# The down projection of the first 128 tokens of a group is put inside the gate/up loop of a transformer block

### Which function is being tuned?

```python
def _qmatmul(x, w_int8, scale):
    y = jnp.einsum('bsh,ho->bso', x, w_int8.astype(x.dtype))
    return y * scale

def _L0_ffn_ref(x, w_gate, w_up, w_down, s_gate, s_up, s_down):   # HIDDEN 2048, INTER 8192
    gate = jax.nn.silu(_qmatmul(x, w_gate, s_gate))
    up = _qmatmul(x, w_up, s_up)
    fuse = gate * up
    return _qmatmul(fuse, w_down, s_down)

x = L0_attn_x                                                     # (4, 2048, 2048) float32
x = x + _L0_attn_ref(_layernorm(x), Wq, Wk, Wv, memory, memory_norm, memory_weight)
x = x + _L0_ffn_ref(_layernorm(x), w_gate, w_up, w_down, s_gate, s_up, s_down)
```

### What does the change do?

In each group the down projection of the first 128 tokens (`emit_down0`) is issued inside the gate/up loop, two iterations behind: after the matmuls of iteration `it` come the four matmuls of down tile `it - 2`, whose load goes to one of the two `wdb` buffers. The second 128 tokens keep the separate loop of 64 tiles and six buffers. The layer norm of the second group is issued ahead of the second-half loop of the first group, before the evacuation of the first 128 tokens, and no longer at the start of its own group. The numbers of loads and matmuls are unchanged.

```diff
--- before.py
+++ after.py
@@ -626,7 +626,8 @@
 
             carry_tsg = t_comb_done_t
             carry_tsu = t_comb_done_t
-            for grp in range(2):
+
+            def emit_ln2(grp, war_ln2_tok):
                 t_ln2 = None
                 for st2 in range(2):
                     loc = grp * 2 + st2
@@ -634,9 +635,35 @@
                     tap = emit_ln(x1[:, loc, :], sl,
                                   [tv_stt[(15, loc)]], war_lnst2[sl])
                     tvl = emit_tr16(sl, lambda c, st2=st2: ln2_fm[:, c, st2 * 128:(st2 + 1) * 128],
-                                    tap, war_ln2)
+                                    tap, war_ln2_tok)
                     war_lnst2[sl] = tvl
                     t_ln2 = tvl
+                return t_ln2
+
+            t_ln2_next = emit_ln2(0, war_ln2)
+            dbanks = [pC, pD, pE, pF]
+            for grp in range(2):
+                t_ln2 = t_ln2_next
+                ttdn0 = {}
+                loc0 = grp * 2
+
+                def emit_down0(ic, grp=grp):
+                    sl = ic % 2
+                    buf = wdb[sl]
+                    t_wd = P.do("g", lambda e, ic=ic, buf=buf: e.dma_start(
+                        out=buf[:], in_=wd_d[ic * 128:(ic + 1) * 128, :]),
+                        waits=[ttdn0.get(ic - 2), war_wd[sl] if ic < 2 else None],
+                        stream="wd%d" % sl)
+                    for dch in range(4):
+                        ttdn0[ic] = P.do("t", lambda e, ic=ic, buf=buf, dch=dch: e.matmul(
+                            dbanks[dch][0:128, 0:512],
+                            A_fu[:, ic, 0:128],
+                            buf[:, dch * 512:(dch + 1) * 512],
+                            start=(ic == 0), stop=(ic == 63)),
+                            waits=([t_wd, tv_f[ic], war_downbanks[dch]]
+                                   if ic == 0 else ([t_wd, tv_f[ic]] if dch == 0 else [])),
+                            inc=(dch == 3))
+
                 ts_g = {}
                 ts_u = {}
                 tt_g = {}
@@ -687,52 +714,69 @@
                                t_comb_done_t if it < 2 else None],
                         relax=True, inc=True)
                     war_gup[wb] = tv_f[it]
+                    if it >= 2:
+                        emit_down0(it - 2)
+                emit_down0(62)
+                emit_down0(63)
                 t_fuse_all = tv_f[63]
                 carry_tsg = ts_g[63]
                 carry_tsu = ts_u[63]
-                dbanks = [pC, pD, pE, pF]
+                if grp == 0:
+                    t_ln2_next = emit_ln2(1, tt_u[63])
+                loc = grp * 2
+                t_last_dn = ttdn0[63]
+                tvy = None
+                for dch in range(4):
+                    tvd2 = P.do("v", lambda e, dch=dch: e.tensor_tensor(
+                        dtmp, dbanks[dch][0:128, 0:512],
+                        sdb[:, dch * 512:(dch + 1) * 512], ALU.mult),
+                        waits=[t_last_dn, t_sdb], inc=True)
+                    tvy = P.do("v", lambda e, loc=loc, dch=dch: e.tensor_add(
+                        x1[:, loc, dch * 512:(dch + 1) * 512],
+                        x1[:, loc, dch * 512:(dch + 1) * 512], dtmp), inc=True)
+                    war_downbanks[dch] = tvy
+                t_y[loc] = P.do("y", lambda e, p=p, loc=loc: e.dma_start(
+                    out=y_d[p * 512 + loc * 128: p * 512 + (loc + 1) * 128, :],
+                    in_=x1[:, loc, :]), waits=[tvy], stream="o%d" % loc)
                 wd_slots = [wdb[0], wdb[1], wub_flat[0], wub_flat[1],
                             wgb_flat[0], wgb_flat[1]]
-                war_wd4 = [war_wd[0], war_wd[1], tt_u[62], tt_u[63],
+                war_wd6 = [ttdn0[62], ttdn0[63], tt_u[62], tt_u[63],
                            tt_g[62], tt_g[63]]
-                for st2 in range(2):
-                    loc = grp * 2 + st2
-                    ttdn = {}
-                    for ic in range(64):
-                        sl = ic % 6
-                        buf = wd_slots[sl]
-                        t_wd = P.do("g", lambda e, ic=ic, buf=buf: e.dma_start(
-                            out=buf[:], in_=wd_d[ic * 128:(ic + 1) * 128, :]),
-                            waits=[ttdn.get(ic - 6), war_wd4[sl] if ic < 6 else None],
-                            stream="wd%d" % sl)
-                        for dch in range(4):
-                            ttdn[ic] = P.do("t", lambda e, ic=ic, buf=buf, dch=dch, st2=st2: e.matmul(
-                                dbanks[dch][0:128, 0:512],
-                                A_fu[:, ic, st2 * 128:(st2 + 1) * 128],
-                                buf[:, dch * 512:(dch + 1) * 512],
-                                start=(ic == 0), stop=(ic == 63)),
-                                waits=([t_wd, t_fuse_all, war_downbanks[dch]]
-                                       if ic == 0 else ([t_wd] if dch == 0 else [])),
-                                inc=(dch == 3))
-                    war_wd4 = [ttdn[60], ttdn[61], ttdn[62], ttdn[63],
-                               ttdn[58], ttdn[59]]
-                    t_last_dn = ttdn[63]
-                    tvy = None
+                loc = grp * 2 + 1
+                ttdn = {}
+                for ic in range(64):
+                    sl = ic % 6
+                    buf = wd_slots[sl]
+                    t_wd = P.do("g", lambda e, ic=ic, buf=buf: e.dma_start(
+                        out=buf[:], in_=wd_d[ic * 128:(ic + 1) * 128, :]),
+                        waits=[ttdn.get(ic - 6), war_wd6[sl] if ic < 6 else None],
+                        stream="wd%d" % sl)
                     for dch in range(4):
-                        tvd2 = P.do("v", lambda e, dch=dch: e.tensor_tensor(
-                            dtmp, dbanks[dch][0:128, 0:512],
-                            sdb[:, dch * 512:(dch + 1) * 512], ALU.mult),
-                            waits=[t_last_dn, t_sdb], inc=True)
-                        tvy = P.do("v", lambda e, loc=loc, dch=dch: e.tensor_add(
-                            x1[:, loc, dch * 512:(dch + 1) * 512],
-                            x1[:, loc, dch * 512:(dch + 1) * 512], dtmp), inc=True)
-                        war_downbanks[dch] = tvy
-                    t_y[loc] = P.do("y", lambda e, p=p, loc=loc: e.dma_start(
-                        out=y_d[p * 512 + loc * 128: p * 512 + (loc + 1) * 128, :],
-                        in_=x1[:, loc, :]), waits=[tvy], stream="o%d" % loc)
-                war_wd = [war_wd4[0], war_wd4[1]]
-                war_wu_reg = [war_wd4[2], war_wd4[3]]
-                war_wg_reg = [war_wd4[4], war_wd4[5]]
+                        ttdn[ic] = P.do("t", lambda e, ic=ic, buf=buf, dch=dch: e.matmul(
+                            dbanks[dch][0:128, 0:512],
+                            A_fu[:, ic, 128:256],
+                            buf[:, dch * 512:(dch + 1) * 512],
+                            start=(ic == 0), stop=(ic == 63)),
+                            waits=([t_wd, t_fuse_all, war_downbanks[dch]]
+                                   if ic == 0 else ([t_wd] if dch == 0 else [])),
+                            inc=(dch == 3))
+                t_last_dn = ttdn[63]
+                tvy = None
+                for dch in range(4):
+                    tvd2 = P.do("v", lambda e, dch=dch: e.tensor_tensor(
+                        dtmp, dbanks[dch][0:128, 0:512],
+                        sdb[:, dch * 512:(dch + 1) * 512], ALU.mult),
+                        waits=[t_last_dn, t_sdb], inc=True)
+                    tvy = P.do("v", lambda e, loc=loc, dch=dch: e.tensor_add(
+                        x1[:, loc, dch * 512:(dch + 1) * 512],
+                        x1[:, loc, dch * 512:(dch + 1) * 512], dtmp), inc=True)
+                    war_downbanks[dch] = tvy
+                t_y[loc] = P.do("y", lambda e, p=p, loc=loc: e.dma_start(
+                    out=y_d[p * 512 + loc * 128: p * 512 + (loc + 1) * 128, :],
+                    in_=x1[:, loc, :]), waits=[tvy], stream="o%d" % loc)
+                war_wd = [ttdn[60], ttdn[61]]
+                war_wu_reg = [ttdn[62], ttdn[63]]
+                war_wg_reg = [ttdn[58], ttdn[59]]
                 war_ln2 = tt_u[63]
             war_arena_p2 = t_last_dn
 
```

### Where does the old version spend its time?

The page is one execution under the profiler, slowest core; times in us unless marked ns, Lnnn a source line. Parts: engine busy times, 40 slices in busy tenths (PEclk is TensorE's granted clock), DMA queues, the critical chain, the costliest instruction groups (busy, mean ns, idle before and its releaser), DMA issues.

```text
span 3425.6 us, 40719 instructions; the slowest of 8 cores (3409.7 to 3425.6 us)
## 1 busy us (share of the span) xinstructions
PE 2521.4 (74%) x14265; PEld 1311.1 (38%) x14265; DVE 629.7 (18%) x1673; ACT 932.5 (27%) x1639; POOL 587.7 (17%) x1071
## 2 busy tenths in 40 slices
PE   3677657787645888768888778784478887588876
PEld 1232222222113776226773222221167742377622
DVE  3323332111255000011000011113610000200000
ACT  1100011999601222001220069992022210122100
POOL 1100010000000222331223310000012233122233
PEclk8788667888756999998999988885589999899999
DMA  4222113000001777995779950000047799577799
GB/s 106 68 43 44 45 60 97 4 4 5 3 0 52 258 259 277 392 359 191 256 255 368 393 185 4 5 4 1 1 174 260 255 355 392 214 246 262 274 391 345
DMA packets 161915, 591.75 MB, mean 173 GB/s; under 512 B 20920, under 2 KB 23096, under 8 KB 157368
## 3 DMA queue, kind: packets, MB, share of 16 engines
q0 software_dynamic: 151344, 552.14, 47.1%
q1 hardware_dynamic: 10376, 37.01, 3.2%
HBM read 325.23 MB, written 8.39 MB: 97 GB/s over the span
## 4 chain that ended last, share of the span: by engine, by line
PE 44%; DMA 23%; DVE 12%; ACT 10%; issue 10%; DVEq 1%; POOL 0%; SPq 0%; ACTq 0%; POOLq 0%
DMA warena<-wd 14%; PE pAB L660 11%; PE pAB L669 10%; ACT arena L464 8%; DMA warena<-wg 7%; PE pCD L290 4%; PE pAB L290 4%; PE pE L476 3%; PE pAB L444 3%; PE pF L476 2%; PE pCD L709 2%; PE pAB L561 2%; DVE stat L193 2%; PE pT L232 1%; DVE x L616 1%
## 5 line engine op out<-in xcount | busy, mean ns | idle before, releaser
L660 PE MATMUL pAB<-ln_fm,warena 128*128 128x256 bf16 x4096 | 496.8, 275 | 113.1 <-DMA warena<-wg 67.5
L669 PE MATMUL pAB<-ln_fm,warena 128*128 128x256 bf16 x4096 | 491.5, 273 | 13.8 <-ACT gtmp L676 8.3
L660 PEld LDWEIGHTS pAB<-ln_fm,warena 128*128 128x128 bf16 x4096 | 390.8, 98 | 204.1 <-issue 155.7
L650 POOL DMA_DIRECT2D warena<-wg x256 | 135.2, 528 | 1852.6 <-PE pAB L660 1488.9
L669 PEld LDWEIGHTS pAB<-ln_fm,warena 128*128 128x128 bf16 x4096 | 400.7, 98 | 66.1 <-issue 18.1
L709 PE MATMUL pCD<-warena,arena 128*128 128x512 bf16 x1024 | 312.0, 385 | 152.2 <-DMA warena<-wd 136.0
L464 ACT ACTIVATE arena<-pAB,bias_s 128x512 bf16<-128x512 f32 x512 | 372.7, 728 | 48.1 <-PE pCD L451 42.3
L464 ACT ACTIVATE arena<-pCD,bias_s 128x512 bf16<-128x512 f32 x512 | 374.9, 732 | 0.0
L704 POOL DMA_DIRECT2D warena<-wd x512 | 270.3, 529 | 422.0 <-PE pF L709 327.5
L444 PE MATMUL pAB<-q_fm,k_fm 64*128 64x512 bf16 x512 | 219.0, 437 | 132.9 <-ACT arena L464 127.8
L684 DVE TENSOR_TENSOR arena<-gtmp,utmp 128x256 bf16<-128x256 bf16 x256 | 74.8, 292 | 989.8 <-ACT utmp L680 989.8
(11 more groups left out here) (106 smaller groups left out, 1631.4 us busy)
## 6 DMA issues: line engine op xcount, KB each, us to landing
warena<-wd POOLq DMA_DIRECT2D x512, 512.0 KB, 6.0
warena<-wg POOLq DMA_DIRECT2D x256, 512.0 KB, 3.5
warena<-wu POOLq DMA_DIRECT2D x256, 512.0 KB, 4.3
xstage<-x SPq DMA_DIRECT2D x16, 1024.0 KB, 4.9
warena<-wqt POOLq DMA_DIRECT2D x16, 512.0 KB, 5.2
x<-x SPq DMA_DIRECT2D x8, 1024.0 KB, 14.8
y<-x SPq DMA_DIRECT2D x8, 1024.0 KB, 4.0
warena<-wkt POOLq DMA_DIRECT2D x8, 512.0 KB, 5.2
```

Of the source, the lines that this page charges most:

```text
L650: t_wg = P.do("g", lambda e, it=it, wb=wb: e.dma_start(out=wgb[wb][:], in_=wg_d[it]), waits=[war_wbuf[wb]] + ([war_wg_reg[wb]] if it < 2 e ...
L660: ttg = P.do("t", lambda e, it=it, wb=wb, c=c: e.matmul(pA[0:128, 0:256], wgb[wb][:, c, :], ln2_fm[:, c, 0:256], start=(c == 0), stop=(c = ...
L669: ttu = P.do("t", lambda e, it=it, wb=wb, c=c: e.matmul(pB[0:128, 0:256], wub[wb][:, c, :], ln2_fm[:, c, 0:256], start=(c == 0), stop=(c = ...
```

### How fast was the old version?

| what | value |
|---|---|
| time, median of 2 runs (lowest to highest) | 3464.69 us (3428.89 to 3500.49) |
| time of the profiled execution | 3427.29 us |
| span of its slowest core | 3425.6 us |
| spans of the 8 cores | 3409.7 to 3425.6 us |
| PE busy in the span | 2521.4 us (74%) |
| mean granted TensorE clock, 8 cores | 0.862 to 0.868 |
| weight loads issued (gate, up, down) | 256, 256, 512, of 512 KB each |

### What happened to the run time?

Faster: a run takes 7.6% less time than it did.

The changed kernel is faster: the ratio to the kernel before is 0.924, with a 95% interval of 0.9207 to 0.9272. The medians are 3183.74 us (11 runs) and 3439.79 us (10 runs); they hold some executions in which a die ran at a lower clock, which the ratio leaves out.

The account below looks back on a forecast made before the run. Gate/up was taken as held by TensorE work plus late-requested tiles, down by DMA throughput, the merged loop nearest TensorE's limit. 3427 - 208 (merged loops) - 10 (boundary) gave about 3210 us; predicted 3215 us, range 3150 to 3300 us.

Parts of the forecast that it names:

- TensorE is the nearer limit: Merged loop: an iteration needs 4.34 us of TensorE against 3.84 us of DMA; 4.5 us expected, 288 us a group.
- The gate wait would mostly vanish: Gate/up loop: about 0.6 us of waiting an iteration mostly goes, with release to use about 5.2 us against 3.5 us landing.
- 208 us for the merged loops: Gate/up and first down loops: a group falls from 344 to 292 us, which over four groups gives 208 us.
- 10 us for the boundary: Group boundary: hiding the last evacuation under the next group's gate/up loop gives perhaps 5 us in each pass.
- the 262 us of the window: Gate/up loop before: taken as 262 us for 64 iterations, 4.09 us each.
- the moved layer norm be waited for in full: Second group's layer norm: still waited for at the boundary it moved to.
- The trailing tiles, sized at 4 us: End of each merged loop: two trailing down tiles take about 4 us, beside 288 us for the iterations.
- The way to a slower kernel: Merged loop: three two-buffer streams queue; gate landing of 8 us gives 384 us a group, about 3590 us; slower given 0.03.

### Why was the prediction right?

**The main cause.** Before, each group ran two loops one after the other, each with TensorE idle for its own reason. In the gate/up loop an iteration took 4.12 us for 3.49 us of matmuls, as its tiles were asked for too late; in the down loop a tile took 1.28 us for 0.86 us, as tiles came at the DMA's pace. Putting one down tile behind each iteration gives a merged iteration of 4.43 to 4.50 us (both groups of the first pass) in place of 4.12 + 1.28 = 5.40 us, 256 times. With only the layer norm's place undone the kernel still took 231.4 us less than before, of 248.4 us in all. That the inserted work fills a wait is shown by the kernel after with those matmuls left out and their loads kept: 213 us less work for TensorE, and only 34 us less time (3144.89 us in one execution).

**The account closes.** At the pace of the first pass, idle time to be had: (4.12 - 3.49) x 256 = 161 us in the gate/up loops, and (1.28 - 0.86) x 256 = 108 us in the down loops that were merged. Left in the merged loop: about (4.46 - 4.35) x 256 = 28 us, and 3.1 to 4.3 us of waiting for the last down tile in each of four groups, 14 us. That makes 227 us, against 231.4 us measured for the merge with the layer norm put back, and with the 17 us of the layer norm's new place 244 us, against 248.4 us of span.

**"TensorE is the nearer limit" of the merged loop, 4.34 us of matmuls, 4.5 us expected.** Right. The median iteration takes 4.36 us, just its matmuls, and with all but two of the 64 down loads left out it takes the same (means 4.46 and 4.47 us). But the margin was thinner than 4.34 against 3.84 us of DMA: with the matmuls out and the loads kept, an iteration took 4.11 us at the median and 4.36 us in the mean, at 361 GB/s, where the separate down loop drew 405 GB/s. So loads that land late, rather than the DMA's rate, are the second limit, and in the mean it all but meets the first; this rests on these rows and was not tested by itself.

**The gate wait would mostly vanish because its load gets more time.** Right in mechanism. Before, the load had two products, 3.5 us, from release to use; after, 5.2 us. The forecast set these against the 3.5 us of landing alone and left out the 0.7 us that pass before GpSimd issues the load; with them it is 4.2 us to be fitted in, too long before and short enough after. With a third buffer for gate and up in the kernel before, each buffer released by its own product and the loops left apart, the wait went as well: 3.49 us an iteration and 3266.8 us in all. About 160 of the 248 us were thus to be had without merging; the rest is the merged down loop's wait and the new order. The Trainium skill's page "DMA: Bandwidth & Descriptors" ("Rules for kernel authors") advises to issue a DMA early and wait on it late, so that its setup overlaps with compute; the run with three buffers agrees, with 200.00 us of TensorE busy in 200.00 us. From issue to landing a gate tile took 3.5 us before, and 3.8 us with the loads of the down tiles beside it. The same page of the Trainium skill ("Anatomy of one DMA") has a fit of 2.0 us plus bytes over 436 GB/s for a load issued by GpSimd, by which an estimate for 512 KB is 3.2 us; the trace lies 0.3 to 0.6 us above it.

**The sum, 208 us for the merged loops + 10 us for the boundary = 218 us, was some 30 us short of the 248.4 us.** The forecast of 3215 us lay 36 us above the 3179.11 us of the profiled execution. The merged loops gave 59.3 and 52.6 us in the two groups of pass 0, where 52 us each had been forecast. The gate/up loop had been taken as the 262 us of the window, which cut its ends off; it took 264.6 us. The order of layer norm and evacuation was sized at 10 us for both passes; putting it back cost 17.0 us. The prediction let the moved layer norm be waited for in full; in fact VectorE began it while the trailing down tiles ran, and the wait for its first half fell from 13.20 to 1.81 us. The trailing tiles, sized at 4 us, took about 5 and 6.5 us in the two groups of the first pass, as the load of the last one is only issued when the tile two before it has been used. In the first group, where the layer norm follows, their wait cost nothing: with the down loads left out it went, and the wait for the layer norm grew from 1.81 to 5.20 us.

**The way to a slower kernel**, gate tiles landing 8 us after issue, did not happen: they landed in 3.8 us at the median.

### What carries over to other kernels?

Before two loops are merged, write down for each what one iteration takes and what its matmuls take, and ask what makes the difference. A wait of the kind "asked too late" can be filled with other work or be removed by asking earlier; here a third buffer and an earlier release were enough for the second, and gave 160 us. A wait for the DMA's rate is another kind: in the run with three buffers a down tile still took 1.28 us, and that wait went only where its transfers moved under other work. After the merge test both limits, one run without the added work and one without the added loads: here neither alone took off more than 1.1% any more.

### What was not expected?

- In the mean the two limits of the merged loop lie at nearly the same place: 4.36 us an iteration without the added matmuls, 4.46 us without the added loads, 4.43 to 4.50 us with both. The means hide a difference: the medians of the first group are 4.11, 4.36 and 4.36 us, and without the added matmuls 17 of 63 iterations take over 4.6 us.
- Adding the loads of the down tiles to the gate/up loop, with hardly any matmuls to go with them, lengthened an iteration from 4.12 to 4.36 us, at 361 GB/s, though the down loop draws 405 GB/s. That the gate landing (3.9 us at the median in that run, against 3.5) makes up part of the difference is argued from these rows, not tested by itself; what makes the long iterations is open.
- The boundary keeps TensorE slow for a while: in 26 us between the first group's loop and the second 128 tokens, in which TensorE was busy for 7.85 us and waited for the layer norm and the evacuation in the rest, the granted clock was 0.51, near the lower of its two levels (1.2 of 2.4 GHz), and the first down tiles behind it took 1.70 us (1405.18 to 1406.88 us) where 0.86 us is usual. Before, the gate product behind the layer norm of the second group paid in the same way, with 3.57 us where 1.91 us is usual, and there the second group now starts at 1.91 us. What this costs in the end was not measured. The window of the kernel after:

```profile
1379.00:1405.00 26.00, 7.85 (x35) 3.72 (x37) 17.35 (x50) 2.03 (x3) 3.36 (x5) 0.51 0.29 102
```
